# First self attention: the order of the value rounding, of constant products and of an output product

## The chip, the core and the metric

The kernel runs on one core of a Trainium2 chip. The metric is the device time of one execution in microseconds; smaller is better. Every time below is from the kernel before the change.

## What is computed

A two-layer perceiver on 256 rows of 512 features: a cross attention to a context of 4096 rows, a self attention in which q, k and v are rounded to an 8-bit float, a small mixture layer, a memory attention to the same context, a second self attention with biases, and a mixture of 64 experts. The change is in the self attentions. The first:

```python
q8, q_scale = act_quant(q)
k8, k_scale = act_quant(k)
scores = jnp.einsum('bhqd,bhkd->bhqk', q8.astype(jnp.float32), k8.astype(jnp.float32))
scores = scores * (q_scale * k_scale) / jnp.sqrt(jnp.float32(hd))
attn = jax.nn.softmax(scores, axis=-1)
v8, v_scale = act_quant(v)
out = jnp.einsum('bhqk,bhkd->bhqd', attn, v8.astype(jnp.float32))
out = out * v_scale
out = out.transpose(0, 2, 1, 3).reshape(B, S, H)
return jnp.einsum('bsh,ho->bso', out, W_out) + b_out
```

There are 16 heads of 32 features and 256 rows. The second self attention is the same without `act_quant`, with biases on q, k and v.

## The kernel before

Each engine has its own program, and semaphores order the programs against each other; within an engine the order is that of the code. `k` is 0 for the first self attention and 1 for the second. The 16 heads go in four groups `f` of four heads, one head to each quarter of the 128 partitions.

For one group, in order:

- TensorE, `scores(f, heads)` (L1191): the scores of heads 0 to 2 and, in a call of its own, of head 3, each head into one bank. Head 3 shares its bank with head 0, so it waits until the maximum of head 0 is taken; the next group's heads 0 to 2 wait for all four maxima.
- VectorE, `maxima(f, heads)` (L1417): one row maximum for each head. Then `split_maxima(f)` (L1425 to L1431): the negated maxima as three 16-bit parts.
- TensorE, `turn_maxima(f)` (L1201): the parts transposed. ScalarE, `move_maxima(f)` (L1344): moved out, in ScalarE's queue behind the exponentials of the group before.
- TensorE, `scores_turned(f)` (L1214, L1218): the scores again, transposed, with the negated maxima added.
- ScalarE, `raise_head(f, r)` (L1354): four exponentials. They go into a ring of eight slots; in the first attention the last two slots also hold data of the value rounding, so the third exponential of group 1 waits for that rounding.
- TensorE, `weigh_group(f)`: the sums of the exponentials (L1236) and the weighted values (L1244), as 32-bit products. Both land in `W_BANK` for groups 0 and 1.
- VectorE, `normalise(f)`: a reciprocal of the sums (L1439) and the product into `xT` (L1442), which counts `ao_moved`.
- TensorE, `project_out(i, c)` (L1251): the output product of row tile `i` with group `c`, two instructions each.

TensorE's program is staggered by a group: in round `f` it makes the first scores of group `f + 1`, turns the maxima of `f`, makes the turned scores of `f`, the fourth scores of `f + 1`, and weighs group `f - 1`. In the last round it makes `project_out(0, 0)`, turns the maxima, makes `project_out(1, 0)` and the turned scores, weighs groups 2 and 3, and makes the other six output products. VectorE has `normalise(0)` ahead of group 3's maxima and the other three behind.

`stay_awake(e, bank, count)` (L135) makes `count` products of the identity with itself, 128 by 128 in 32 bits, two instructions each. Nobody reads them. In the rounds of the first attention they stand, seven each, ahead of the first scores of groups 1 and 2, and go to `W_BANK`.

`round_to_e4m3(2, v8)` (L1404 to L1410) is the last step of rounding v, three instructions on VectorE. It stands between the maxima of heads 0 to 2 and of head 3 of group 1. Its `quant_done` is awaited by group 1's third exponential and by `weigh_group(0)`.

Of the kernel before, what the change touches and what calls it, by code (L numbers as in the profile page):

```python
# [63 lines left out]
def build(nc, a, out):  # L64
    ctx = ExitStack()
    with ctx:
        def sems(names):
            return [ctx.enter_context(nc.semaphore(n)) for n in names.split()]
# [63 lines left out]
        def stay_awake(e, bank, count):  # L132

            for _ in range(count):
                e.matmul(bank[:, 0:P], ident[:], ident[:], start=True, stop=True)  # L135
# [943 lines left out]
        def att_memory(tag):  # L1079
# [19 lines left out]
        as_done, as_max, as_negs, as_turned, as_moved, as_doneT, as_raised, as_summed, as_weighed, ao_moved = sems(  # L1099
            "as_done as_max as_negs as_turned as_moved as_doneT as_raised as_summed as_weighed ao_moved")  # L1100
        att_out, att_added = sems("att_out att_added")

        W_BANK = twin[:, D:2 * D]

        def row_bank(r):

            return banks[r % 3][:]

        def turned_bank(r):
            return banks[3 + r][:] if r < 3 else twin[:, 0:D]  # L1110

        def sum_bank(f):

            return W_BANK[:, T:2 * T] if f < 2 else banks[(0, 5)[f - 2]][:, 0:T]

        def value_bank(f):
            return W_BANK[:, 0:T] if f < 3 else banks[4][:, 0:T]
# [12 lines left out]
        def head_rows(r):  # L1130
            return slice(SHD * r, SHD * (r + 1))
# [12 lines left out]
        def project_values(e, k, i):  # L1144
            w = att_mem[k][0]
            e.wait_ge(att_w_in[2], ATT_W[k])
            e.wait_ge(ln_xT, TT * (1 if k == 0 else 4) + i + 1)
            matmuls(e, v_bank(k, i), [(xT[:, c, i * P:(i + 1) * P], w[:, 2, c, :]) for c in range(DT)]).then_inc(av_projected, 1)
# [29 lines left out]
        def tensor_attention(e, k):  # L1178
# [4 lines left out]
            def scores(f, heads):  # L1183
                if heads[0]:
                    e.wait_ge(as_max, base + SHG * f + 1)
                elif f:
                    e.wait_ge(as_max, base + SHG * f)
                for n in range(TT):
                    for r in heads:
                        rows = head_rows(r)  # L1190
                        t = e.matmul(row_bank(r)[:, n * T:(n + 1) * T], qs[rows, f, n * P:(n + 1) * P], ks[rows, f, :], start=True, stop=True)  # L1191
                t.then_inc(as_done, 1)

            def turn_maxima(f):
                if f:
                    e.wait_ge(as_raised, base + SHG * (f - 1) + 1)
                elif k:
                    e.wait_ge(qk_moved, 4 * k + 3)
                e.wait_ge(as_negs, 4 * k + f + 1)
                for n in range(TT):  # L1200
                    t = e.matmul(turned_bank(0)[:, n * P:(n + 1) * P], negs[:, f % 2, n, :], ident_bf[:], start=True, stop=True)  # L1201
                t.then_inc(as_turned, 1)

            def scores_turned(f):

                e.wait_ge(as_moved, 4 * k + f + 1)
                if f:
                    e.wait_ge(as_raised, base + SHG * f)
                elif k:
                    e.wait_ge(qk_moved, 4 * (k + 1))  # L1210
                for kt in range(TT):
                    for r in range(SHG):
                        rows = head_rows(r)
                        e.matmul(turned_bank(r)[:, kt * T:(kt + 1) * T], ks[rows, f, kt * P:(kt + 1) * P], qs[rows, f, :],  # L1214
                                 start=True, stop=False)
                    for r in range(SHG):
                        three = slice(SHD * r, SHD * r + 3)
                        t = e.matmul(turned_bank(r)[:, kt * T:(kt + 1) * T], ones_bf[three, :], negsT[three, f % 2, :],  # L1218
                                     start=False, stop=True)
                t.then_inc(as_doneT, 1)  # L1220

            def weigh_group(f):

                e.wait_ge(as_raised, base + SHG * (f + 1))
                if f == 0:
                    if k == 0:
                        e.wait_ge(quant_done, 3)
                    else:
                        e.wait_ge(av_moved, TT * (k + 1))
                if f == 1:  # L1230
                    e.wait_ge(ao_moved, 4 * k + 1)
                if f == 2:
                    e.wait_ge(as_max, base + SH)
                for kt in range(TT):
                    for r in range(SHG):
                        t = e.matmul(sum_bank(f)[head_rows(r)], ones_32[:], eT[:, (SHG * f + r) % RING, kt * T:(kt + 1) * T],  # L1236
                                     start=(kt == 0), stop=(kt == TT - 1))
                t.then_inc(as_summed, 1)
                if f == 2:
                    e.wait_ge(ao_moved, 4 * k + 2)  # L1240
                for kt in range(TT):
                    for r in range(SHG):
                        h = SHG * f + r
                        t = e.matmul(value_bank(f)[head_rows(r)], vs[:, kt, h * SHD:(h + 1) * SHD], eT[:, h % RING, kt * T:(kt + 1) * T],  # L1244
                                     start=(kt == 0), stop=(kt == TT - 1))
                t.then_inc(as_weighed, 1)

            def project_out(i, c):

                e.wait_ge(ao_moved, 4 * k + c + 1)  # L1250
                t = e.matmul(OUT_OF[i][:], xT[:, c, i * P:(i + 1) * P], w_out[:, c, :], start=(c == 0), stop=(c == DT - 1))  # L1251
                if c == DT - 1:
                    t.then_inc(att_out, 1)
# [29 lines left out]
            for f in range(4):  # L1283
                if f + 1 < 4:
                    if f + 1 == 2 and k:
                        e.wait_ge(qk_moved, 4 * (k + 1))
                    if f < 2 and k == 0:
                        stay_awake(e, W_BANK, 7)
                    scores(f + 1, (0, 1, 2))
                else:  # L1290
                    e.wait_ge(as_max, base + SH)
                    e.wait_ge(att_wout_in, 16 * (k + 1))
                    project_out(0, 0)
                turn_maxima(f)
                if f == 3:
                    project_out(1, 0)
                scores_turned(f)
                if f + 1 < 4:
                    scores(f + 1, (3,))
                if f == 0 and k:  # L1300
                    project_values(e, k, 1)
                if f:
                    weigh_group(f - 1)
            weigh_group(3)
            project_out(0, 1)
            project_out(0, 2)
# [73 lines left out]
        def vector_attention(e, k):  # L1380
# [31 lines left out]
            def maxima(f, heads):  # L1412
                e.wait_ge(as_done, 2 * (4 * k + f) + (2 if heads[0] else 1))
                if f >= 2 and not heads[0]:
                    e.wait_ge(as_negs, 4 * k + f - 1)
                for r in heads:
                    e.tensor_reduce(mx[:, f % 2, :, r], row_bank(r).rearrange("p (n t) -> p n t", n=TT), AX.X, ALU.max).then_inc(as_max, 1)  # L1417

            def split_maxima(f):

                parts = negs[:, f % 2].rearrange("p n (r c) -> p n r c", c=SHD)
                if f >= 2:
                    e.wait_ge(as_turned, 4 * k + f - 1)
                e.wait_ge(as_max, SH * k + SHG * (f + 1))
                own.done(e.tensor_scalar(parts[:, :, :, 0], mx[:, f % 2], -1.0, None, ALU.mult))  # L1425
                own.wait(e)
                own.done(e.scalar_tensor_tensor(rest[:], mx[:, f % 2], -1.0, parts[:, :, :, 0], ALU.mult, ALU.subtract))
                own.wait(e)
                own.done(e.tensor_copy(parts[:, :, :, 1], rest[:]))
                own.wait(e)  # L1430
                e.tensor_tensor(parts[:, :, :, 2], rest[:], parts[:, :, :, 1], ALU.subtract).then_inc(as_negs, 1)  # L1431
# [39 lines left out]
            for f in range(1, 4):  # L1471
                if f == 3:
                    normalise(0)
                maxima(f, (0, 1, 2))
                if f == 1 and k == 0:
                    round_to_e4m3(2, v8[:])
                maxima(f, (3,))
                split_maxima(f)
                if f == 1 and k:
                    add_v_bias(1)  # L1480
            normalise(1)
# [973 lines left out]
```

## Time and profile before

| | |
|---|---|
| runs | 1652.34, 1652.85, 1652.99 us, median 1652.85 |
| profiled execution | 1653.18 us, its span 1651.3 us |
| TensorE matmul busy | 1616.2 us, 98% of the span |
| VectorE busy | 1077.6 us, 65% |
| ScalarE busy | 695.5 us, 42% |
| the chain that ended last | TensorE 75%, issue 13%, VectorE 4%, DMA 3%, ScalarE 2%, GpSimd 2% |

The busy shares are means over stages with different limits. The first self attention takes some 40 us of the span, from about 1194 to 1236, and the second runs from about 1402 to 1438. The times in the rows below are microseconds from the start of the span. PE is TensorE's matmul, PEld its weight load, DVE is VectorE, ACT ScalarE. A note in brackets tells how long the engine sat idle ahead of the instruction and what released it.

### The profile page before, as it was taken

What the parts mean: (1) busy time and instruction counts of PE and PEld (TensorE: products, weight loads), DVE (VectorE), ACT (ScalarE), POOL (GpSimd) and SP (SyncE); (2) the same over time, 40 slices, a digit from 0 to 9 for tenths busy, and PEclk for the clock granted to TensorE, in tenths of its full rate; (3) what the DMA queues carried; (4) which work ended last, traced back from release to release, by engine and by line L of the source; (5) the groups of instructions that cost most, each with busy time, mean ns of one, the idle gap of its engine ahead of it and who ended that gap; (6) DMA issues with size and microseconds to landing.
All of it is one profiled execution on the core that took longest, in us unless ns stands there. A gap on an engine that the chain in (4) does not pass through costs nothing.

```text
span 1651.3 us, 23484 instructions
## 1 busy us (share of the span) xinstructions
PE 1616.2 (98%) x9220; PEld 1278.0 (77%) x9220; DVE 1077.6 (65%) x1716; ACT 695.5 (42%) x948; POOL 130.8 (8%) x218
## 2 busy tenths in 40 slices
PE   8999999999999999999999999999979999999998
PEld 7888888888888888888888888888747746555454
DVE  4455777777777777776777769999483741743333
ACT  3443554444445454444444546656331321322221
POOL 0001000000100000010000001111000000021110
PEclk9999999999999999999999999999999999999999
DMA  6777555554565555555445453335211516479994
GB/s 220 224 231 198 154 132 153 150 151 122 170 163 141 147 141 153 128 173 141 128 132 131 128 134 111 101 103 176 96 71 43 204 51 275 206 221 424 422 423 186
DMA packets 125517, 283.00 MB, mean 171 GB/s; under 512 B 7712, under 2 KB 83680, under 8 KB 119264
## 3 DMA queue, kind: packets, MB, share of 16 engines
q1 hardware_dynamic: 103104, 200.75, 38.2%
q0 software_dynamic: 22304, 80.75, 16.0%
q8 instruction: 74, 1.21, 0.3%
q14 instruction: 35, 0.29, 0.1%
HBM read 206.99 MB, written 74.48 MB: 170 GB/s over the span
## 4 chain that ended last, share of the span: by engine, by line
PE 75%; issue 13%; DVE 4%; DMA 3%; ACT 2%; POOL 2%; SPq 0%; DVEq 0%; POOLq 0%; ACTq 0%
PE bank L473 18%; PE bank L41 17%; PE bank L443 15%; PE bank L488 8%; PE bank L2090 5%; PE bank L1709 3%; PE bank L2129 2%; PE bank L2115 2%; PE bank L515 1%; PE bank L2119 1%; DMA v_dram<-v_out 1%; PE bank L2075 1%; POOL v_back L1031 1%; DMA wv_parts<-wv_dram 1%; DMA rows<-xn_dram,ids 1%
## 5 line engine op out<-in xcount | busy, mean ns | idle before, releaser
L473 PE MATMUL bank<-wv_parts,cT_hi 128*128 128x512 f32 x1024 | 333.6, 390 | 3.2 <-DVE wv_parts L766 1.7
L473 PEld LDWEIGHTS bank<-wv_parts,cT_hi 128*128 128x128 f32 x1024 | 192.3, 188 | 43.7 <-DMA wv_parts<-wv_dram 2.0
L853 DVE TENSOR_TENSOR e_lo<-S,e_hi 128x1024 fp32r<-128x1024 f32 (+1 forms) x129 | 156.8, 1215 | 86.2 <-ACT e_hi L646 83.7
L443 PE MATMUL bank<-cT_hi,wk_hi 128*128 128x512 f32 x512 | 204.7, 400 | 0.0
L443 PE MATMUL bank<-cT_hi,wk_lo 128*128 128x512 f32 x512 | 200.6, 392 | 0.0
L637 ACT ACTIVATE S<-S 128x1024 f32<-128x1024 f32 (+1 forms) x129 | 135.9, 1053 | 152.3 <-DVE S L832 151.8
L473 PE MATMUL bank<-wv_parts,cT_lo 128*128 128x512 f32 x512 | 199.4, 389 | 0.0
L443 PE MATMUL bank<-cT_lo,wk_hi 128*128 128x512 f32 x512 | 199.2, 389 | 0.0
L646 ACT CAST e_hi<-S 128x1024 fp32r<-128x1024 f32 (+1 forms) x129 | 134.9, 1046 | 137.0 <-PE bank L488 132.1
L845 DVE TENSOR_TENSOR esum<-esum,S 128x512 f32<-128x512 f32 x210 | 145.0, 690 | 71.7 <-ACT S L637 68.1
L488 PE MATMUL bank<-e_hi,v_back 128*128 128x256 f32 x880 | 167.0, 287 | 0.2 <-DMA v_back<-v_dram 0.2
L805 DVE TENSOR_TENSOR mx<-mx,S 128x512 f32<-128x512 f32 x222 | 152.9, 689 | 13.6 <-ACT S L631 9.8
L832 DVE TENSOR_TENSOR S<-S,mrow 128x1024 f32<-128x1024 f32 (+1 forms) x129 | 155.5, 1207 | 2.6 <-POOL mrow L1044 2.6
L41 PE MATMUL bank<-q_hi,k_hi 128*128 128x256 f32 x512 | 146.1, 285 | 4.7 <-DVE k_lo L792 4.5
L41 PE MATMUL bank<-q_lo,k_hi 128*128 128x256 f32 x512 | 144.8, 283 | 0.0
L41 PE MATMUL bank<-q_hi,k_lo 128*128 128x256 f32 x512 | 144.8, 283 | 0.0
L488 PEld LDWEIGHTS bank<-e_hi,v_back 128*128 128x128 f32 x880 | 138.7, 191 | 4.1 <-issue 1.7
L615 ACT CAST k_hi<-bank 128x512 fp32r<-128x512 f32 x128 | 75.1, 587 | 152.1 <-PE bank L443 152.1
L631 ACT COPY S<-bank 128x1024 f32<-128x1024 f32 x128 | 128.7, 1005 | 8.6 <-PE bank L41 8.3
L1031 POOL DMA_DIRECT2D v_back<-v_dram x110 | 59.0, 536 | 837.1 <-PE bank L488 823.3
L488 PE MATMUL bank<-e_lo,v_back 128*128 128x256 f32 x440 | 124.4, 283 | 0.0
L858 DVE TENSOR_TENSOR v_out<-bank,v_out 128x512 fp32r<-128x512 f32 x112 | 76.9, 687 | 61.0 <-ACT v_out L658 61.0
(287 smaller groups left out, 2606.8 us busy)
## 6 DMA issues: line engine op xcount, KB each, us to landing
w<-in_w_moe SPq DMA_DIRECT2D x32, 2304.0 KB, 15.2
v_dram<-v_out SPq DMA_DIRECT2D x112, 512.0 KB, 4.7
v_back<-v_dram POOLq DMA_DIRECT2D x110, 512.0 KB
ctx_nat<-in_ctx SPq DMA_DIRECT2D x8, 1024.0 KB, 4.7
ctx_raw<-in_ctxT SPq DMA_DIRECT2D x7, 1024.0 KB, 8.5
v_dram<-v_back SPq DMA_DIRECT2D x14, 512.0 KB, 4.9
v_late<-v_dram POOLq DMA_DIRECT2D x14, 512.0 KB
wv_parts<-wv_dram POOLq DMA_DIRECT2D x6, 1024.0 KB, 9.4
```

The lines of the kernel that those rows point to most:

```text
L41: last = e.matmul(dst, lhs, rhs, start=(n == 0), stop=(n == len(terms) - 1))
L443: t = e.matmul(banks[b][:], l, r, start=(c == 0 and m == 0), stop=(c == DT - 1 and m == 2))
L473: t = e.matmul(banks[b][:], l, r, start=(c == 0 and m == 0), stop=(c == DT - 1 and m == 2))
L488: t = e.matmul(banks[O_BANK][:, 0:T], v[:, i, l, :], r[:, i, :], start=(j == 0 and i == 0 and m == 0), stop=(j == NCH - 1 and i == CT - 1 ...
L631: e.copy(S[:, j * CT:(j + 1) * CT, :].rearrange("p a t -> p (a t)"), twin[:]).then_inc(s_stored, 1)
L637: e.activation(Sj, Sj, ACT.Exp).then_inc(raised, 1)
L646: e.copy(e_place(n)[0][:, of_chunk(0, m), :], S[:, of_chunk(j, m), :]).then_inc(e_rounded, 1)
L805: own.done(e.tensor_tensor(mx[:], mx[:], two, ALU.max))
L832: e.tensor_tensor(Sj, Sj, mrow[:].unsqueeze(1).to_broadcast([P, CT if m is None else CT // 2, T]), ALU.subtract).then_inc(shifted, 1)
L845: e.tensor_tensor(esum[:], esum[:], two, ALU.add).then_inc(e_summed, 1)
L853: e.tensor_tensor(lo, S[:, of_chunk(j, m), :], hi.bitcast(F32), ALU.subtract).then_inc(e_split, 1)
L2090: t = e.matmul(banks[UP_BANKS[p % 2]][rows, 0:2 * FF], inputs[:, s * P // 2:(s + 1) * P // 2], ring[p % N_RING][:, s * UPW + c * 2 * FF:s ...
```

## The change

On VectorE, in group 1 of the first attention, `round_to_e4m3(2, v8)` goes from between the two maxima calls to behind `split_maxima(1)`.

On TensorE, the `stay_awake` calls of the first attention are spread: seven stay ahead of group 1's first scores; three come between the turning and the turned scores of group 0; two instead of seven are left ahead of group 2's first scores; two come on each side of the turning of group 1's maxima; seven behind group 1's turned scores; three behind group 2's turned scores, after a new wait for `ao_moved` of group 0, since they write the bank that `normalise(0)` reads.

In both attentions `project_out(0, 0)` goes behind the turning of group 3's maxima, and `project_out(1, 0)` from there to behind `weigh_group(2)`.

```diff
--- before.py
+++ after.py
@@ -1285,22 +1285,31 @@
                     if f + 1 == 2 and k:
                         e.wait_ge(qk_moved, 4 * (k + 1))
                     if f < 2 and k == 0:
-                        stay_awake(e, W_BANK, 7)
+                        stay_awake(e, W_BANK, (7, 2)[f])
                     scores(f + 1, (0, 1, 2))
                 else:
                     e.wait_ge(as_max, base + SH)
                     e.wait_ge(att_wout_in, 16 * (k + 1))
+                if f == 1 and k == 0:
+                    stay_awake(e, W_BANK, 2)
+                turn_maxima(f)
+                if f < 2 and k == 0:
+                    stay_awake(e, W_BANK, 3 - f)
+                if f == 3:
                     project_out(0, 0)
-                turn_maxima(f)
-                if f == 3:
-                    project_out(1, 0)
                 scores_turned(f)
+                if f == 1 and k == 0:
+                    stay_awake(e, W_BANK, 7)
+                elif f == 2 and k == 0:
+                    e.wait_ge(ao_moved, 1)
+                    stay_awake(e, W_BANK, 3)
                 if f + 1 < 4:
                     scores(f + 1, (3,))
                 if f == 0 and k:
                     project_values(e, k, 1)
                 if f:
                     weigh_group(f - 1)
+            project_out(1, 0)
             weigh_group(3)
             project_out(0, 1)
             project_out(0, 2)
@@ -1472,10 +1481,10 @@
                 if f == 3:
                     normalise(0)
                 maxima(f, (0, 1, 2))
+                maxima(f, (3,))
+                split_maxima(f)
                 if f == 1 and k == 0:
                     round_to_e4m3(2, v8[:])
-                maxima(f, (3,))
-                split_maxima(f)
                 if f == 1 and k:
                     add_v_bias(1)
             normalise(1)
```

## Rows read from the trace of the kernel before

**Rows 1.** the chain of waits in order of time, 1210 to 1230: start, us, what.

```profile
1218.82 1.86 PE bank L1236 x16
```

**Rows 2.** stretches: length, then PE, PEld, DVE, ACT, POOL busy; granted clock; DMA.

```profile
1208.00:1211.50 3.50, 1.13 (x25) 0.67 (x25) 3.36 (x9) 0.37 (x1) 0.00 (x0) 1.00 0.00 0
1212.00:1215.00 3.00, 3.00 (x32) 1.30 (x24) 1.35 (x5) 2.13 (x4) 0.00 (x0) 0.50 0.00 0
1215.50:1218.50 3.00, 1.12 (x25) 0.51 (x20) 2.96 (x4) 1.81 (x4) 0.00 (x0) 1.00 0.00 0
1219.00:1222.00 3.00, 3.00 (x32) 1.18 (x24) 1.90 (x6) 0.49 (x1) 0.00 (x0) 0.50 0.02 5
1402.00:1438.00 36.00, 34.32 (x342) 19.69 (x341) 24.68 (x45) 11.48 (x25) 0.00 (x0) 1.00 0.57 243
```

**Rows 3.** timeline, VectorE, first attention: start, us, instruction, idle before and its releaser.

```profile
1205.41 0.68 DVE L1404 TENSOR_SCALAR l_eT<-l_eT 128x1024 uint32<-128x1024 uint32 x1
...
1208.59 0.68 DVE L1417 TENSOR_REDUCE l_mx<-bank 128x2 f32<-128x512 f32 x1
...
1209.31 0.18 DVE L1425 TENSOR_SCALAR negs<-l_mx 128x8 bf16<-128x8 f32 x1
...
1210.04 2.56 DVE L1417 TENSOR_REDUCE l_mx<-bank 128x2 f32<-128x512 f32 x4
...
1215.50 1.76 DVE L1439 RECIPROCAL l_inv<-bank 128x256 f32<-128x256 f32 x1 [1.94 <-PE bank L1244]
...
1217.69 2.48 DVE L1417 TENSOR_REDUCE l_mx<-bank 128x2 f32<-128x512 f32 x4
...
1220.27 0.18 DVE L1425 TENSOR_SCALAR negs<-l_mx 128x8 bf16<-128x8 f32 x1
```

**Rows 4.** timeline, TensorE's matmuls, first attention.

```profile
1204.86 0.29 PE L1214 MATMUL bank<-l_q,l_k 32*128 32x256 bf16 x4 [0.80 <-ACT negsT L1344]
...
1205.32 0.38 PE L1191 MATMUL bank<-l_k,l_q 32*128 32x256 bf16 x2
...
1205.63 1.83 PE L135 MATMUL bank<-ident 128*128 128x128 f32 x14
...
1209.34 0.39 PE L1191 MATMUL bank<-l_k,l_q 32*128 32x256 bf16 x6 [1.88 <-DVE l_mx L1417]
...
1210.30 0.27 PE L1201 MATMUL bank<-ident_bf,negs 128*128 128x128 bf16 x2 [0.57 <-DVE negs L1431]
...
1211.81 1.87 PE L1236 MATMUL bank<-l_eT,ones 128*32 128x256 f32 x16
...
1218.43 0.39 PE L1191 MATMUL bank<-l_k,l_q 32*128 32x256 bf16 x2 [1.42 <-DVE l_mx L1417]
...
1223.24 0.28 PE L1201 MATMUL bank<-ident_bf,negs 128*128 128x128 bf16 x2
...
1224.36 0.29 PE L1214 MATMUL bank<-l_q,l_k 32*128 32x256 bf16 x4
...
1224.91 1.07 PE L1236 MATMUL bank<-l_eT,ones 128*32 128x256 f32 x16
...
1227.51 1.07 PE L1236 MATMUL bank<-l_eT,ones 128*32 128x256 f32 x16 [0.66 <-ACT l_eT L1354]
...
1229.37 2.84 PE L1251 MATMUL bank<-l_w_out,xT 128*128 128x512 f32 x6
```

**Rows 5.** timeline, TensorE and VectorE, second attention.

```profile
1424.80 1.07 PE L1236 MATMUL bank<-l_eT,ones 128*32 128x256 f32 x16
...
1426.36 0.20 DVE L1431 TENSOR_TENSOR negs<-l_rest,negs 128x8 bf16<-128x8 f32 x1
...
1426.86 1.76 DVE L1439 RECIPROCAL l_inv<-bank 128x256 f32<-128x256 f32 x1 [0.31 <-PE bank L1244]
...
1427.63 0.28 PE L1201 MATMUL bank<-ident_bf,negs 128*128 128x128 bf16 x2
...
1432.28 1.07 PE L1236 MATMUL bank<-l_eT,ones 128*32 128x256 f32 x16 [0.29 <-ACT l_eT L1354]
```

## The prediction

> **What bounds the kernel now.** I read the page first: TensorE is busy nearly all the time, so a gain has to come from a stretch where it is slow or waits. The chain that ended last, in order of time, shows such a stretch in the first self attention (about 1194 to 1236): it alternates between VectorE's maxima and reciprocals and TensorE's weighings, and the sums of group 1's weighing stand in it with 1.86 us [rows 1]. Then the table by stretches: TensorE's granted clock is 0.50, its level of 1.2 GHz, from 1212 to 1215 and from 1219 to 1222, and 1.00 (2.4 GHz) between them and before [rows 2]. What TensorE did before each fall is in the same rows: busy 1.13 of 3.50 us, and 1.12 of 3.00 us. In both stretches VectorE is busy nearly throughout and TensorE waits for it. The second attention, with the same weighings, has clock 1.00 all through. Last, the timelines of VectorE and TensorE give the order of work and the handovers [rows 3 to 5].
>
> The price of the low clock: from the start of a weighing to the reciprocal that waits for it takes 1424.80 to 1426.86 = 2.06 us at full clock [rows 5] and 1211.81 to 1215.50 = 3.69 us in group 0 of the first attention [rows 3, 4], 1.63 us more. Both low stretches hold one weighing.
>
> **The change, part by part.** I follow the first attention through, in times of the profiled run, with the clock at 1.00. In the trace the first reducing of group 2 (1210.04) waits for nothing but the queue ahead of it, so VectorE's order counts from the start.
>
> *Rounding behind the negated maxima.* It takes 1205.41 to 1208.59 = 3.18 us of VectorE wherever it stands [rows 3]. Now the fourth maximum of group 1 goes first. It must wait for the scores of head 3, issued at 1205.32 and done 0.38 later [rows 4]; the handover is bounded by 0 and 0.2 (the nearest row, VectorE to TensorE at 1208.59 + 0.68 to 1209.34, has 0.07), and I take 0.05: 1205.75. The splitting follows 0.72 later (1208.59 to 1209.31), the rounding 0.73 after that (1209.31 to 1210.04) [rows 3], at 1207.20, and group 2's maxima at 1210.38, which is 0.34 us **later** than before. What this buys is on TensorE: group 2's first scores, which stood idle for 1.88 us until 1209.34, go at 1206.5; the turning of group 1's maxima, at 1210.30, goes at 1207.5, and its turned scores at about 1208.4, where ScalarE is the limit: the four exponentials of group 0 hold it until about 1208.0, as 3.15 us lie between turned scores and the weighing that needs their exponentials (1224.36 to 1227.51) [rows 4]. ScalarE's third exponential of group 1 waits for the rounding (1210.4); its results are wanted only after 1214, so this costs nothing.
>
> *The constants.* Seven calls are 14 instructions in 1.83 us [rows 4]: some 0.22 us a call, and up to 0.2 us to start and to drain. Calls before/after by place: 0/3 ahead of group 0's turned scores, 7/2 ahead of group 2's first scores, 0/2 on each side of group 1's turning, 0/7 behind its turned scores, 0/3 ahead of group 3's fourth scores: 12 more calls, some 2.7 us of TensorE, were no wait to cover them. The cover: the three in group 0 have 0.80 us of idle time ahead of 1204.86 [rows 4], so they cost 0 to 0.1 (0.05 taken); each pair in group 1 stands beside VectorE's splitting or ScalarE's last exponential; the seven run from 1208.9 to 1210.7 and the fourth scores of group 2 wait for VectorE anyway, until 1210.43 + 0.74 = 1211.2 (1217.69 to 1218.43); the three in group 2 stand behind a new wait for group 0's normalised output. Queued behind that wait are group 3's fourth scores and group 1's weighing, and for these VectorE waits. At full clock the three calls end some 0.3 us after the first maximum of group 3 that the scores wait for; VectorE then still has two maxima to do, so this is covered. At half clock it is not (below).
>
> *Group 0's weighing.* It goes at 1211.2 + 0.31 (1205.32 to 1205.63, from such scores to the next instruction) = 1211.5, and at full clock its reciprocal could start at 1213.55. VectorE comes to it later: maxima from 1210.43, the splitting 2.58 later (1217.69 to 1220.27), and what follows it 0.73 after that [rows 3], so the reciprocal starts at about 1213.8 instead of 1215.50. So **1.7 us** are gained, and VectorE's queue is what is late next.
>
> *Group 1's weighing and the negated maxima of group 3.* From that reciprocal to the start of group 3's splitting is VectorE's own work, 1215.50 to 1220.27 = 4.77 us [rows 3]: 1218.6. The weighing, at about 1217.3, frees TensorE at 1219.2 at full clock (1227.51 to 1229.37 is 1.86 for a weighing [rows 4]). The turning follows the splitting's start by 0.99 (1209.31 to 1210.30): 1219.6, where it was at 1223.24. So **3.65 us** are gained up to here.
>
> *The output products.* The first product moves behind the turning, the second from there to behind group 2's weighing; each pair of instructions is about 1.0 us, as turning and one product together took 1223.24 to 1224.36 = 1.12. So turned scores at 1219.6 + 1.12 = 1220.7; group 2's weighing 0.55 later (1224.36 to 1224.91), 1.86 for it, 1.0 for the product: group 3's weighing at 1224.1 to 1224.2. ScalarE's exponentials allow it at 1220.7 + 3.15 = 1223.85. Before, TensorE stood 0.66 us waiting for them at 1227.51 [rows 4]; now TensorE's own queue is last, and the product costs some 0.25 us of the gain. Group 3's weighing comes **3.35 us** earlier (3.2 to 3.45 by the bounds above).
>
> *The second attention* gets the order of products alone. Group 3's splitting ended there at 1426.36 + 0.20; the turning, at 1427.63 behind the first product, can go at 1426.7. From the turning to group 3's weighing it was 1427.63 to 1432.28 = 4.65, with one product and, at the end, 0.29 to 0.37 of waiting for exponentials; now a second product of 1.0 takes the place of that wait: 1426.7 + 5.3 = 1432.0 [rows 5], **0.25 us** earlier (0.2 to 0.35).
>
> What lies behind either attention waits for these results through TensorE, VectorE and ScalarE, and its weights are loaded on their signals, so it shifts as a whole. Sum: 3.35 + 0.25 = 3.6 us. The profiled execution took 1653.18 us (span 1651.3 and 1.9 around it), which gives 1649.55; it lies 0.33 above the median of the runs, 1652.85, from which the forecast is **1649.2 us**.
>
> **The rivals.** *One fall remains.* The constants fill the stretches ahead of both weighings (some 2.9 us of TensorE in 1208 to 1211.5 and 2.5 in 1215.5 to 1218.5, by the above), against 1.1 in each before. But between group 3's first scores and its fourth, TensorE still has a wait near 1214 and one near 1215.5. A low clock in one weighing: in group 0's, the reciprocal starts at 1211.5 + 3.69 = 1215.2, 1.4 late; in group 1's, TensorE is free at 1219.2 + 1.63 = 1220.8 instead of turning at 1219.6. Either way the gain is 3.6 - 1.3 = 2.3 us: 1650.5.
> The Trainium skill ("TensorE: Matmul & The Clock Gate", What's actually happening) holds that the moment of a transition is not tied to the kernel's start and differs between runs. By that, one execution could show this rival and another the forecast. The trace speaks against much of it here: the runs before lie within 0.65 us of each other, less than one fall costs.
>
> *It does not do what it says:* both falls stay where they were. Then the earlier start of group 0's weighing gives 0.3, the three constants at half clock take it back, the second attention gives 0.25: 1652.6. Against it: the stretches ahead of the falls change most.
>
> *Slower.* Five calls are taken away ahead of group 2's first scores. If the clock falls there, before 1208.9, the seven behind the turned scores run at 1.2 GHz: 14 instructions at double price end at about 1212.3 instead of 1210.7, the fourth scores go at 1212.3, group 0's weighing at 1212.6 and its reciprocal at 1216.3, 0.8 later than now; the next three, at half clock too, push group 1's weighing to 1220.5 and TensorE is free 1.86 + 1.63 later, at 1224.0, 0.8 behind the turning of before. With the products as above (1.12, 0.55, 1.86 and 1.0 to group 3's weighing, where 4.27 stood) this ends 1.0 later, less 0.25: 1653.6. It decides from the point where the constants outlast VectorE's first maximum of group 2. Against it: TensorE is more densely used from 1205 to 1208.5 than in the stretches before the falls.
>
> **How the numbers follow.** The forecast has 0.66; one fall left 0.19; no effect 0.06; slower 0.06 (half of it by more than its price, should the low clock last into the weighings behind); a gain over 4.2 us 0.03. A measurement of this kernel can tell some 0.2% (3.3 us, so 1649.55) from no change. The forecast lies only 0.35 us beyond that, so of its 0.66 I put 0.57 beyond it; with the 0.03 this makes 0.60 faster. Slower by over 0.2% is 0.03, and 0.37 is within. The range holds the forecast with its bounds and one fall left: 1648.6 to 1651.0.
>
> **What would show it.** Right: clock 1.00 from 1205 to 1230, group 0's reciprocal at about 1213.8 right behind the splitting, the turning of group 3 at 1219.6, group 3's weighing at 1224.1 released by TensorE's own queue and not by an exponential; in the second attention 0.3 us less to group 3's weighing. Wrong: a stretch with 0.50, a first maximum of group 2 far from 1210.4, or a wait of VectorE for group 3's fourth scores (constants on the path); or all this as said and yet a later stage that takes the gain back.

## The result and the profile after

The changed kernel took 1650.94 us (median of 22 runs, 1648.53 to 1654.08), the kernel before, run beside it, 1653.94 us (22 runs, 1650.86 to 1657.35). The ratio is 0.9984, 95% interval 0.9978 to 0.9989: faster by 0.16%, which is within the 0.2% of "no change", and the interval just reaches beyond. The profiled execution took 1649.69 us, its span 1647.9 us; TensorE's matmuls are busy 1616.6 us of it.

The stretches that [rows 2] shows before, in the changed kernel (columns as there). The changed kernel comes to the first attention 0.54 us later (first scores at 1199.41 for 1198.87), so times here stand against those of before less 0.54:

```profile
1208.00:1211.50 3.50, 3.15 (x37) 2.55 (x36) 3.36 (x4) 2.47 (x5) 0.00 (x0) 1.00 0.00 0
1212.00:1215.00 3.00, 2.54 (x41) 1.18 (x40) 2.79 (x8) 0.50 (x2) 0.00 (x0) 1.00 0.00 0
1215.50:1218.50 3.00, 2.28 (x40) 1.41 (x32) 2.96 (x6) 2.42 (x4) 0.00 (x0) 1.00 0.02 5
1219.00:1222.00 3.00, 2.68 (x44) 1.07 (x38) 2.82 (x6) 0.55 (x2) 0.00 (x0) 1.00 0.00 0
1402.00:1438.00 36.00, 34.44 (x330) 19.10 (x329) 26.31 (x49) 10.87 (x23) 0.55 (x1) 1.00 0.49 209
```

The granted clock is 1.00 in both stretches that had 0.50, and TensorE's busy time ahead of them is 3.15 of 3.50 and 2.28 of 3.00 us instead of 1.13 and 1.12.

The timeline of TensorE and VectorE in the changed kernel, which answers to [rows 3 to 5]:

```profile
1199.41 0.39 PE L1191 MATMUL bank<-l_k,l_q 32*128 32x256 bf16 x6 [0.37 <-DVE l_k L1419]
...
1206.29 0.69 DVE L1426 TENSOR_REDUCE l_mx<-bank 128x2 f32<-128x512 f32 x1 [0.25 <-PE bank L1191]
1207.01 0.18 DVE L1434 TENSOR_SCALAR negs<-l_mx 128x8 bf16<-128x8 f32 x1
1207.04 0.39 PE L1191 MATMUL bank<-l_k,l_q 32*128 32x256 bf16 x6
1207.75 0.69 DVE L1413 TENSOR_SCALAR l_eT<-l_eT 128x1024 uint32<-128x1024 uint32 x1
...
1209.38 1.83 PE L135 MATMUL bank<-ident 128*128 128x128 f32 x14
1210.94 2.48 DVE L1426 TENSOR_REDUCE l_mx<-bank 128x2 f32<-128x512 f32 x4
1211.69 0.39 PE L1191 MATMUL bank<-l_k,l_q 32*128 32x256 bf16 x2 [0.48 <-DVE l_mx L1426]
1212.00 1.07 PE L1236 MATMUL bank<-l_eT,ones 128*32 128x256 f32 x16
1214.27 1.75 DVE L1448 RECIPROCAL l_inv<-bank 128x256 f32<-128x256 f32 x1
...
1216.59 0.94 PE L135 MATMUL bank<-ident 128*128 128x128 f32 x6 [0.72 <-DVE xT L1451]
1217.46 0.39 PE L1191 MATMUL bank<-l_k,l_q 32*128 32x256 bf16 x2
...
1220.03 0.27 PE L1201 MATMUL bank<-ident_bf,negs 128*128 128x128 bf16 x2 [0.32 <-DVE negs L1440]
1221.70 1.07 PE L1236 MATMUL bank<-l_eT,ones 128*32 128x256 f32 x16
1223.56 1.13 PE L1251 MATMUL bank<-l_w_out,xT 128*128 128x512 f32 x2
1224.62 1.07 PE L1236 MATMUL bank<-l_eT,ones 128*32 128x256 f32 x16
...
1423.79 0.27 PE L1201 MATMUL bank<-ident_bf,negs 128*128 128x128 bf16 x2
1429.13 1.07 PE L1236 MATMUL bank<-l_eT,ones 128*32 128x256 f32 x16
```

VectorE's reciprocal at 1214.27 carries no bracket: it waits for nothing but the splitting ahead of it, where it stood 1.94 us for the weighing before [rows 3]. The weighing at 1224.62 carries none either: TensorE's own queue is last, not an exponential as in [rows 4].

The chain of waits of the changed kernel (start, us, what), from the place where [rows 1] had the sums of group 1's weighing:

```profile
1210.94 2.49 DVE l_mx L1426 x4
...
1214.27 1.76 DVE l_inv L1448
...
1220.30 0.91 PE bank L1251 x2
1221.21 0.22 PE bank L1214 x4
```

No weighing stands in the chain until the turning of group 3; from there on it is TensorE's. The stage works as the prediction has it. The time of the whole kernel doesn't show all of it, and that is what the experiments are about.

### The profile page after: what moved, and what is told of

The parts are those of the page before. It is cut to its first block, busy times and chain, and to the rows that moved or that the text cites. A ratio compares the mean times of both kernels' runs of the same rounds, so it can differ in the third digit from the quotient of the medians.

```text
span 1647.9 us, 23532 instructions
## 1 busy us (share of the span) xinstructions
PE 1616.6 (98%) x9244; PEld 1280.2 (78%) x9244; DVE 1077.6 (65%) x1716; ACT 696.1 (42%) x948; POOL 130.8 (8%) x218
## 4 chain that ended last, share of the span: by engine, by line
PE 76%; issue 13%; DVE 4%; DMA 2%; ACT 2%; POOL 2%; SPq 0%; DVEq 0%; POOLq 0%; ACTq 0%
PE bank L473 18%; PE bank L41 17%; PE bank L443 15%; PE bank L488 8%; PE bank L2099 5%; PE bank L1718 3%; PE bank L2138 2%; PE bank L2124 2%; PE bank L2128 1%; PE bank L515 1%; DMA v_dram<-v_out 1%; PE bank L2084 1%; POOL v_back L1031 1%; DMA wv_parts<-wv_dram 1%; PE bank L1251 1%
## 5 line engine op out<-in xcount | busy, mean ns | idle before, releaser
L805 DVE TENSOR_TENSOR mx<-mx,S 128x512 f32<-128x512 f32 x222 | 153.0, 689 | 13.5 <-ACT S L631 9.7
```

What stands on the lines that cost most here:

```text
L805: own.done(e.tensor_tensor(mx[:], mx[:], two, ALU.max))
```

## The experiments

To compare executions I use three lengths read from the timeline: from the start of the span to the first scores (L1191), from there to the sums of group 3's weighing (the last L1236), here called the **stage**, and the same length in the second attention. The stage is 28.64 us in the profile of before and 25.21 in that of after; the second 29.38 and 29.14. The ratios below are to the kernel before on the same chip; the profiles come from several chips. Each timed kernel had 11 runs unless another number stands there. A **fall** is a change of the granted clock from 1.00 to 0.50, a **low stretch** the time that it stays there.

**Both kernels again.** One theory: the moments at which the clock falls, and what is lost by them, differ between executions. The rival: something behind the stage gives the gain back. No edit.

> The kernel before, unchanged, for its granted clock in many executions. Theory A: the moments at which the clock can change differ between executions, and so do the number and places of the stretches at 1.2 GHz; the mean granted clock of the executions then runs over several values (0.997 to 0.999) and each 0.001 of it costs about 1.7 us; from the first scores of the first attention to group 3's weighing it takes 28.6 us with both weighings at low clock, some 27 with one. Rival B: the clock falls at the same two places in every execution, the mean clock is 0.998 throughout, and the spread has another cause.

> The changed kernel, unchanged. Theory A: in the first attention no stretch at 1.2 GHz and 25.2 us from the first scores to group 3's weighing, as in its first profile; executions with a mean clock of 0.999 or less have their low stretches elsewhere (at the end of the cross attention near 1168 us, in the first 20 us, or at the end), places that the kernel before has too. The ratio to before comes out between 0.9978 and 0.9989 again. Rival B: the low stretches of the slower executions lie in the first attention itself, where the constants do not suffice when the moments fall otherwise; then 26.5 us or more in it.

The kernel before against itself: 1652.81 us, ratio 0.9994 [0.9985, 1.0003], mean granted clock of its executions 0.993 to 0.998 and so not 0.998 throughout, stage 28.58. The changed kernel: 1649.77 us, 0.9980 [0.9970, 0.9989], stage 25.18. Stretches of the changed kernel's second profile:

```profile
1173.50:1176.50 3.00, 3.00 (x4) 1.04 (x4) 0.00 (x0) 0.00 (x0) 0.00 (x0) 0.50 0.00 0
1195.00:1232.00 37.00, 33.05 (x345) 20.65 (x344) 31.95 (x61) 16.61 (x26) 0.70 (x2) 1.00 0.22 87
```

The stage is as short as in the first profile and at clock 1.00 throughout, but there is a low stretch that ends some 24 us ahead of it, where the code was not changed, and the first scores come at 1201.27. So executions do differ. Nothing behind the stage gives anything back: the lengths from there to the second attention and to the end are as before (the table below).

**One part at a time.** `const_only` has the constants of the changed kernel and the order of before in everything else:

```diff
-                        stay_awake(e, W_BANK, 7)
+                        stay_awake(e, W_BANK, (7, 2)[f])
...
+                if f < 2 and k == 0:
+                    stay_awake(e, W_BANK, 3 - f)
...
+                if f == 1 and k == 0:
+                    stay_awake(e, W_BANK, 7)
+                elif f == 2 and k == 0:
+                    e.wait_ge(ao_moved, 1)
+                    stay_awake(e, W_BANK, 3)
```

> The constants as after the change; rounding and output products as before. Theory A (the rounding behind the split is what gives the seven constants of group 1 their cover): clock 1.00 in the first attention, but the seven stand in front of group 2's fourth scores for 1.7 us, VectorE waits for them, and group 0's reciprocal comes at the same time after the first scores as before (16.6 to 17.0 us); to group 3's weighing 27.0 us, 1.6 less than before. Rival (the clock is all that counts, the order of VectorE nothing): 25.4 us to group 3's weighing, 3 us less.

1656.29 us, 1.0013 [1.0004, 1.0022]: 0.13% slower than before. The stage took 30.63 us, longer than both theories had. Its stretches and its timeline:

```profile
1206.00:1210.00 4.00, 1.00 (x12) 0.64 (x10) 3.79 (x6) 2.40 (x4) 0.00 (x0) 1.00 0.00 0
1212.00:1215.00 3.00, 3.00 (x25) 2.59 (x18) 0.38 (x1) 2.36 (x4) 0.00 (x0) 0.55 0.00 0
1221.50:1224.50 3.00, 3.00 (x32) 1.18 (x24) 1.60 (x6) 0.17 (x1) 0.00 (x0) 0.51 0.00 0
```

```profile
1209.79 0.39 PE L1191 MATMUL bank<-l_k,l_q 32*128 32x256 bf16 x6 [3.00 <-DVE l_mx L1426]
...
1212.52 2.86 PE L135 MATMUL bank<-ident 128*128 128x128 f32 x14
...
1215.31 0.39 PE L1191 MATMUL bank<-l_k,l_q 32*128 32x256 bf16 x2
...
1215.73 0.69 DVE L1426 TENSOR_REDUCE l_mx<-bank 128x2 f32<-128x512 f32 x1 [3.35 <-PE bank L1191]
```

With the rounding still in the way, TensorE waits 3.00 us for the fourth maximum of group 1, with five constant calls fewer to fill that wait. The clock falls, the seven calls behind the turned scores run in 2.86 us instead of 1.83 and start late, and VectorE stands 3.35 us until the fourth scores get through. This is the mechanism of the prediction's slower rival; it decides where the constants come behind a long wait instead of ahead of one. A second low stretch follows on group 1's weighing at 1221.5.

`order_only` has the two moves, of the rounding and of the products, and the constants of before. The moves of the products are as in the change; that of the rounding:

```diff
...
                 maxima(f, (0, 1, 2))
-                if f == 1 and k == 0:
-                    round_to_e4m3(2, v8[:])
                 maxima(f, (3,))
                 split_maxima(f)
+                if f == 1 and k == 0:
+                    round_to_e4m3(2, v8[:])
```

> Rounding and output products as after the change, the constants as before. Theory A (the constants hold the clock): both weighings still run at 1.2 GHz in most executions, 27.6 us from the first scores to group 3's weighing, 1 us less than before, and 0.25 us less in the second attention. Rival (the rounding's new place closes the waits, the constants do little): clock 1.00 in at least the first weighing, 26 us or less.

1654.37 us, 1.0005 [0.9996, 1.0014]. The stage took 27.86 us, with three low stretches:

```profile
1206.00:1209.00 3.00, 3.00 (x18) 2.62 (x13) 2.27 (x7) 2.42 (x4) 0.00 (x0) 0.50 0.00 0
1212.50:1215.50 3.00, 3.00 (x32) 1.22 (x24) 1.86 (x6) 1.07 (x2) 0.00 (x0) 0.50 0.00 0
1219.50:1222.50 3.00, 3.00 (x30) 1.14 (x22) 1.69 (x6) 0.38 (x1) 0.00 (x0) 0.50 0.03 5
```

The order alone doesn't hold the clock and gains nothing that can be measured. The profile is of its fastest execution (1652.46 us, mean clock 0.997); five of the eleven have a mean clock of 0.994 or 0.995, and what their stages took isn't shown. Neither half is worth anything by itself.

`round_const` has the rounding and the constants; the products stay as before:

```diff
+                    project_out(0, 0)
...
-                    project_out(0, 0)
+                    project_out(1, 0)
...
-            project_out(1, 0)
             weigh_group(3)
```

(from the changed kernel)

> The change without its third part: rounding and constants as after, output products as before in both attentions. Theory A (the products cost TensorE 0.25 us in the one place and give 0.5 in the other): from the first scores of the first attention to group 3's weighing 25.45 us instead of 25.2, released by an exponential; in the second attention 29.4 instead of 29.15. Rival (the products carry the 3.65 us up to the turning): 26.2 us or more in the first attention.

1652.00 us, 0.9991 [0.9982, 1.0000]; stage 25.44, second attention 29.37. Its timeline at the end of the stage:

```profile
1224.06 1.07 PE L1236 MATMUL bank<-l_eT,ones 128*32 128x256 f32 x16 [0.66 <-ACT l_eT L1363]
```

The weighing waits 0.66 us for the exponential again, the same as in [rows 4]. The order of the products is thus worth 25.44 - 25.2 = 0.24 us in the stage and 29.37 - 29.13 = 0.24 in the second attention.

**Taking single constants away.** `drop_f0` is the changed kernel without the three calls of group 0:

```diff
-                if f < 2 and k == 0:
-                    stay_awake(e, W_BANK, 3 - f)
+                if f == 1 and k == 0:
+                    stay_awake(e, W_BANK, 2)
```

> The change without the three constant calls between the turning and the turned scores of group 0. Theory A (a third place where the clock can fall, at about 1205, lies ahead of group 1's maxima, and these calls close it): no change in executions at full clock, but a lower mean clock than the changed kernel's over all executions (0.9985 or less against 0.999), and a mean time 0.3 to 0.8 us above it. Rival (these three calls do nothing): the mean clock and the mean time are the changed kernel's.

1651.87 us, 0.9993 [0.9984, 1.0002]; mean granted clock of its executions 0.9979, low as theory A had it; stage 27.38.

```profile
1203.00:1207.00 4.00, 2.42 (x35) 1.34 (x36) 3.58 (x10) 3.24 (x5) 0.00 (x0) 1.00 0.22 82
1207.50:1210.50 3.00, 3.00 (x27) 2.19 (x26) 2.83 (x5) 1.27 (x3) 0.00 (x0) 0.50 0.00 0
1211.00:1214.00 3.00, 3.00 (x16) 2.64 (x14) 1.71 (x3) 2.00 (x4) 0.00 (x0) 0.50 0.00 0
```

Without them two low stretches follow one another in this profile, 2.2 us of the stage. The profile of before shows no fall at 1207, and the prediction gave these calls no gain at all.

`drop_g2` is the changed kernel without the wait for `ao_moved` and the three calls behind it:

```diff
-                elif f == 2 and k == 0:
-                    e.wait_ge(ao_moved, 1)
-                    stay_awake(e, W_BANK, 3)
```

> The changed kernel without the wait and the three constant calls of group 2. Theory C (the stretch from 1213.7 to 1217 is where the changed kernel itself can still lose the clock ahead of group 1's weighing, and these calls close only a part of it): the mean clock falls to 0.998 or less and the mean time rises by 0.5 to 1.2 us over the changed kernel's; a low stretch that begins between 1215 and 1220 in the profile of most executions. At full clock nothing changes (25.2 us). Theory A (the stage is safe, losses lie elsewhere): mean clock 0.9989 as the changed kernel's, and the same time.

1652.31 us (9 runs), 0.9982 [0.9972, 0.9992]; the mean granted clock of its executions, 0.9991, was not lower than the changed kernel's, against the expectation. Its profile shows a fall in the stage, which took 26.19 us:

```profile
1216.00:1218.50 2.50, 1.15 (x22) 0.60 (x26) 2.46 (x5) 1.78 (x4) 0.00 (x0) 1.00 0.03 7
1219.00:1222.00 3.00, 3.00 (x30) 1.33 (x20) 1.76 (x7) 0.18 (x2) 0.00 (x0) 0.50 0.00 0
```

By the time, these three calls can't be told from nothing; one profile says that their place can fall without them.

**Where the rest is lost: more profiles.** Three of before, one execution each, and three of the changed kernel with runs. No edit.

> The kernel before, a further profile. Open: the changed kernel takes 25.2 us from the first scores of the first attention to group 3's weighing in all five of its profiles, so the forecast of 3.4 us there holds against 28.6; yet the mean over executions moved by 2.9 in all, not 3.65. Theory D (the first attention of the kernel before costs less in executions where the low stretches lie beside the weighings instead of on them): in one of three profiles 27.0 to 28.2 us, with low stretches that begin elsewhere than 1211.8 and 1218.6. Theory E (28.6 in every execution; the difference is lost behind): 28.5 to 28.7 in all.

> As the run before it: theory D 27.0 to 28.2 us in some of the profiles of the kernel before, theory E 28.5 to 28.7 in each.

> As the two runs before it: theory D 27.0 to 28.2 us in some of the profiles of the kernel before, theory E 28.5 to 28.7 in each.

> The changed kernel once more, for where its executions lose the clock. Theory A (elsewhere only): no stretch at 1.2 GHz between 1195 and 1230, 25.2 us from the first scores to group 3's weighing. Theory C (in some executions group 1's weighing still loses it, as one run with more constants ahead of the norm showed at 1218): in one of two or three profiles a low stretch that begins between 1215 and 1219, and some 26.5 us.

> As the run before it, the changed kernel again: theory A 25.2 us in the first attention in every profile, theory C 26.5 us in one of two or three. Over its 11 executions a mean clock of 0.9990 and a mean of 1650.8 us by either.

> The changed kernel beside the two others of this chip: mean clock 0.9986 to 0.9992, 2.5 to 3.3 us under before. Theory C: between the two others in clock and time. Theory A: all three alike.

The stage of before took 30.10, 28.60 and 28.38 us in these three: outside what either theory gave in two of them. The changed kernel's took 25.20, 25.20 and 25.18, all at clock 1.00; its ratios were 0.9983 [0.9974, 0.9992], 0.9974 [0.9965, 0.9983] and 0.9985 [0.9976, 0.9994]. The first and third of the kernel before, by stretches:

```profile
1208.00:1210.50 2.50, 0.39 (x6) 0.12 (x6) 2.36 (x7) 0.27 (x1) 0.00 (x0) 1.00 0.00 0
1211.00:1224.50 13.50, 11.99 (x109) 4.83 (x110) 8.78 (x19) 5.51 (x10) 0.00 (x0) 0.50 0.00 1
```

```profile
1206.00:1209.00 3.00, 3.00 (x14) 2.86 (x14) 2.86 (x4) 2.25 (x4) 0.00 (x0) 0.50 0.00 0
1212.50:1215.50 3.00, 3.00 (x35) 1.22 (x26) 1.15 (x5) 1.93 (x4) 0.00 (x0) 0.50 0.00 0
1219.50:1222.50 3.00, 3.00 (x25) 1.35 (x18) 1.83 (x7) 0.26 (x1) 0.00 (x0) 0.50 0.02 5
```

So an execution of the kernel before can have two falls in the stage (three of its five profiles), three (the first at the place that the three calls of group 0 close), or a single low stretch of 13.5 us. The means of the five profiles of each kernel, in us:

| | to the first scores | stage | between | second | to the end | span |
|---|---|---|---|---|---|---|
| before | 1199.48 | 28.86 | 175.40 | 29.37 | 218.95 | 1652.06 |
| after | 1200.66 | 25.19 | 175.38 | 29.14 | 218.79 | 1649.16 |
| difference | +1.18 | -3.67 | -0.02 | -0.23 | -0.16 | -2.90 |

Everything from the first scores on gains 4.08 us. What doesn't fit stands ahead of them, in code that is the same in both; the first scores come at 1198.87 to 1201.22 in the kernel before, at 1199.30 to 1202.90 in the changed one. The latest is the last profile of the changed kernel; VectorE's timeline there, and then in the first profile of the changed kernel, at the same instruction of the cross attention:

```profile
1042.59 0.71 DVE L812 TENSOR_REDUCE mxr<-mx 128x256 f32<-128x512 f32 x1
```

```profile
1040.73 0.71 DVE L812 TENSOR_REDUCE mxr<-mx 128x256 f32<-128x512 f32 x1
```

It is 1.86 us late there already, and 1202.90 - 1199.41 = 3.49 at the first scores; the other 1.63 are a low stretch ahead of the projections:

```profile
1174.50:1177.50 3.00, 3.00 (x4) 1.31 (x5) 0.00 (x0) 0.00 (x0) 0.00 (x0) 0.50 0.00 0
```

The five profiles of a kernel are not from the same chips, and the time up to 1040 differs between chips. The three profiles from chip 1 (the last one of the changed kernel, and `drop_g2` above and `stage2_b` below, which have the same code up to there) reach this instruction at 1041.62 to 1042.59; the four from chip 2 (`before_again`, `after_again`, `const_only`, `order_only`) at 1040.31 to 1040.65. The kernel before has no profile from chip 1.

**Filling the other places.** `fill_norm` is the changed kernel with 18 instead of 12 calls ahead of the first attention's norm; `fill_both` has that and four calls more near 1138:

```diff
             weigh(h - 1, NCH - 1)
+            stay_awake(e, banks[K_BANK], 4)
...
-                stay_awake(e, banks[0], 12)
+                stay_awake(e, banks[0], 18)
```

> The changed kernel with 18 instead of 12 constant calls ahead of the first attention's norm. Theory A (most executions of the changed kernel that are not at full clock lose it in the wait near 1170, ahead of the projections): the mean clock rises to 0.9995 or more, the median comes to 1649.2 or a little below, and executions at 1650.5 to 1652 become rare. Rival (the slower executions have another cause, or lose the clock elsewhere): the same spread as the changed kernel, median 1650 to 1651.

> As the kernel with 18 calls ahead of the norm, and with 4 more calls ahead of the last but one head's output product of the cross attention (near 1138), where one execution of an experiment lost the clock. Theory A: the mean clock is 1.000 in nearly all executions and the median 1649.0 to 1649.3; a cost of up to 0.2 us if the four calls outlast the wait. Rival: no better than 18 calls alone, or worse.

1650.32 us, 0.9986 [0.9977, 0.9995], and 1650.45 us, 0.9981 [0.9971, 0.9991]: no better than the changed kernel's five ratios, 0.9974 to 0.9985. The profile of `fill_both` has no low stretch and a stage of 25.19. That of `fill_norm` is the one profile with the change's work whole in which the clock fell inside the stage (26.45 us, 1.25 more than without; the prediction's rival of one fall has 1.2 for that place), and it fell in the experts' gather as well:

```profile
1215.00:1218.00 3.00, 1.93 (x28) 1.30 (x32) 2.96 (x5) 2.27 (x5) 0.00 (x0) 1.00 0.00 0
1218.50:1221.50 3.00, 3.00 (x31) 1.32 (x23) 1.33 (x6) 0.00 (x0) 0.00 (x0) 0.50 0.00 0
1474.50:1477.50 3.00, 3.00 (x12) 1.04 (x13) 0.58 (x3) 0.59 (x1) 2.08 (x3) 0.50 0.99 421
```

`stage2` puts two calls into the wait for group 2's exponentials, `stage2_b` is the same kernel again, and `fill_stage` has these and the calls of `fill_both`:

```diff
+                if f == 2 and k == 0:
+                    e.wait_ge(as_raised, SHG * f)
+                    stay_awake(e, turned_bank(3), 2)
```

> The changed kernel with two more constant calls between the turning and the turned scores of group 2, in the bank of the fourth head's exponentials, which ScalarE has read by then. Theory C (the waits from 1213.7 to 1217 are what lets the clock fall in some executions): mean clock 0.9994 or more, mean time 0.4 to 0.8 us below the changed kernel's 1650.8; no cost at full clock, since VectorE sets the pace there. Theory A (nothing is lost there): mean clock 0.9990 and 1650.8 us as before, or 0.1 more.

> The same two calls, and the constants ahead of the norm (18) and ahead of the last but one output product of the cross attention (4). Theory C with losses elsewhere filled too: nearly all executions at a mean clock of 1.000 or 0.999, mean time 1649.3 to 1650.0, ratio to before 0.9972 to 0.9980. If the remaining losses lie in other places (the first 20 us, the gather of the experts near 1470), no better than with the two calls alone.

> The changed kernel with two more calls ahead of group 2's turned scores, a second time beside the changed kernel on one chip. Theory C: mean clock 0.9994 or more, mean time 0.4 to 1.0 us below the changed kernel's of this chip. Theory A (its seven executions so far were luck): mean clock 0.9989 and the same time.

1650.17 us (7 runs), 0.9970 [0.9959, 0.9981], beside 0.9983 and 0.9974 for the changed kernel on that chip; 1650.71 us (8 runs), 0.9975 [0.9965, 0.9986]; and again 1652.32 us, 0.9978 [0.9969, 0.9987], beside 0.9985. Their stages took 25.18 to 25.20. All intervals overlap the changed kernel's, so none of these is shown to beat it. The mean granted clock of `stage2` was 0.9999 in its 7 runs, as theory C had it, and that of the same kernel in 11 further runs 0.9989, as theory A had it: the first was luck, as far as these runs show.

## Why the prediction was right in the stage and short on the whole

Against the first profile of the changed kernel, less the 0.54 us of its later start:

- **Rounding behind the maxima.** The first maximum of group 2 was to start at 1210.38; it did at 1210.40. That the rounding buys TensorE's wait, not VectorE's time, holds: with the rounding in its old place `const_only` waited 3.00 us there.
- **Group 0's weighing.** Reciprocal forecast at 1213.8, measured 1213.73, behind the splitting as said.
- **Turning of group 3.** 1219.6 forecast, 1219.49 measured.
- **Group 3's weighing.** 1224.1 to 1224.2 forecast, 1224.08 measured, released by TensorE's queue as said. The gain, forecast as 3.35, was 28.64 - 25.21 = 3.43.
- **Second attention.** 0.25 forecast, 0.24 measured.
- **The wait for `ao_moved`.** TensorE's three calls began at 1216.59 after 0.72 us of waiting and the fourth scores followed at 1217.46, before VectorE needed them: covered.
- **The three calls of group 0** were priced at a cost of 0.05 and no gain. They close a third place; in the one profile without them the stage took 2.2 us more.

The step that failed is the one from the stage to the time of the kernel. For the profiled execution the prediction's sum gave 1649.55 us, and it took 1649.69; what missed is the step from there to the median of the runs. It has two parts. First, the base: the forecast was set from the median of three runs, 1652.85; of 22 it is 1653.94, 1.09 us more. Second, the gain: 3.65 forecast, 3.00 measured. The interval of the ratio, 0.9978 to 0.9989, is a gain of 1.8 to 3.6 us, so 3.65 lies at its edge and this part is barely clear of the scatter. Together they are the 1650.94 - 1649.2 = 1.74 us of the miss, which leaves the time at the upper edge of the range and the change, by 0.04%, on the side of "within 0.2%".

Both rest on the three runs of before: the sum takes its base from their median, and one sentence holds that they lie within 0.65 us of each other, less than one fall costs, and so speak against executions that differ. Three runs were too few to say this. The 139 timed executions of the kernel before that stand beside the kernels above went from 1649.70 to 1659.04 us (medians by chip 1653.20 to 1655.17), and its five profiles show three patterns of low stretches in the stage alone. Of the changed kernel, 22 of 66 timed executions have a mean granted clock of 1.000, with a median of 1649.66 us, near the forecast; the other 44, from 0.999 down to 0.996, have 1651.96. The forecast describes the executions with the highest clock, not the middle of all. The kernel before divides in the same way, so this explains the base more than the gain: on the three chips where both kernels ran, its executions at 0.998 or more (what its profiles with two falls and no other have) and those of the changed kernel at 1.000 differ by 3.7 to 4.2 us in the median (on one chip with a single execution of the latter), the remaining ones of each by 3.2 to 3.4. This is a rough division, since a fall behind TensorE's last product lowers the mean clock and costs nothing: the first profile of the changed kernel has 0.999 and no other fall. The rival "one fall remains", 1650.5, is nearer to the median, but no profile of the changed kernel shows its mechanism: none of the five has a fall in the stage. That some of its other executions have one, as that of `fill_norm` did, isn't excluded.

The Trainium skill ("TensorE: Matmul & The Clock Gate", What's actually happening) holds that the moment of a transition is not tied to the start of the kernel and differs between runs. The traces agree: in the kernel before, the first row of the stage at 0.50 begins 6.8 us after the first scores in one profile (1206 less 1199.17) and 13.1 in another (1212 less 1198.87).

**What stays open.** The stage and what follows gain 4.08 us in the means of five profiles, the runs about 3.1 (the mean of the five ratios is 0.9981). In these profiles the difference stands ahead of the stage. Of its 1.18 us, 0.77 are there by 1040, and these are not shown to come from the change: they come for the most part from the two profiles of the changed kernel at 1041.76 (chip 13) and 1042.59 (chip 1), chips from which the kernel before has none; the other three stand at 1040.62 to 1040.73, those of before at 1040.22 to 1040.90. Without the 0.77 the spans differ by 3.67 us, near the forecast and at the edge of the result's interval. The rest is a fall ahead of the projections (two of five profiles after, one of five before). Whether falls come more often at that place and in the experts' gather because the stage no longer has them, or whether so few profiles can't tell, isn't settled. Two of the three profiles with a fall in the gather (`drop_g2`, `fill_norm`, `fill_stage`) have one in the stage too, so they give that idea no support. More calls ahead of the projections changed no time that could be measured; in the gather none were tried.

## What to carry to other kernels

Place constant products that keep the clock up by the waits of the order of work that the change leaves. Here the constants alone made the kernel 0.13% slower, the reordering alone made no difference that could be measured, and together they took 3.4 us out of the stage. Read the low stretches in several executions before choosing the places, since one profile shows some of them and not others. And forecast the time from many executions, since one profile and three runs can agree and still both miss the middle by 1 us. Where profiles of two kernels are compared, take them from the same chip.

## What the runs showed of the hardware that was not expected

- A low stretch can last: 1211 to 1224.5 at clock 0.50 in one execution, with TensorE busy 11.99 of the 13.50 us.
- The clock can differ over the same instructions: with the changed kernel's constants in the stage it was 1.00 throughout in the five profiles of that kernel, and in `fill_norm`, whose edit lies ahead of the stage, it was 0.50 from 1218.5 to 1221.5.
- One execution of the changed kernel was 1.86 us later than another by 1040, ahead of anything that the change touches and with the clock at 1.00 in every stretch up to there. Chips differ in it: the three profiles from chip 1 are at 1041.62 to 1042.59 there, the four from chip 2 at 1040.31 to 1040.65.
- A fall can cost nothing: in the first profile of the changed kernel the clock is at 0.50 only from about 1646.5 us on, behind TensorE's last product (1644.5), and the mean granted clock of the execution is 0.999.
